# Graph attention: the running maxima in one piece on VectorE with block transposes, and the exponents moved ahead of the last quad's one-hots and sums

## What was changed

The carry across units moves from one partition to a layout that a block transpose of VectorE (32 by 32) can make: tiles of 64 partitions, two rows in use. The four trips over TensorE, the copies out of PSUM and one group of eight filler matmuls (`keep_busy`) are gone, and scores, maxima and what goes into the exponents run on VectorE in one piece ahead of the row products and sums of the turn before. On ScalarE the exponents come ahead of the spread one-hots, both halves of those ahead of the last quad's one-hots, and the next turn's first one-hots (`one_hot(0, ...)`) come behind `picked`. On TensorE the second spread and the turned exponents come ahead of the last quad's sums. One small DMA per turn (`tot_last`) is gone. The core of the diff:

```diff
-        under = ["end", "top", "under"] + (["firsts"] if own_max else []) + ["shrink"]
-        V = (["rescale", "rows0"] + scored + ["rows1", "add0", "add1", "add2", "add3", "col1", "carried", "carry",
-             "add4", "add5", "add6", "add7", "rows2", "begin", "full", "bwd", "rows3",
-             "add8", "add9", "add10", "add11", "col2", "back"] + under
-             + ["add12", "add13", "add14", "add15", "factor"])
-        A = (["ext0", "away1", "hot1", "ext1", "away2", "hot2", "ext2", "far_r0", "hot_r0", "away3", "hot3", "ext3", "far_r1", "hot_r1", "exp", "alphas",
-              "away0", "hot0", "parts", "picked", "own"] + (["selfs"] if own_max else []))
-        M = ["scores", "mm0", "mm1", "mm2", "mm3", "trip1", "mm4", "mm5", "mm6", "mm7", "trip2", "mm8", "mm9", "mm10", "mm11",
-             "trip3", "spread0", "trip4", "mm12", "mm13", "mm14", "mm15", "back_turned", "spread1", "joined"]
+        under = ["top", "under"] + (["firsts"] if own_max else []) + ["shrink"]
+        V = (["rescale", "rows0"] + scored + ["turn1", "carried", "turn2", "full", "bwd", "turn3", "back", "turn4", "carry"] + under
+             + ["rows1", "add0", "add1", "add2", "add3", "rows2", "add4", "add5", "add6", "add7", "rows3",
+                "add8", "add9", "add10", "add11", "add12", "add13", "add14", "add15", "factor"])
+        A = (["ext0", "away1", "hot1", "ext1", "away2", "hot2", "ext2", "exp", "far_r0", "hot_r0", "far_r1", "hot_r1",
+              "away3", "hot3", "ext3", "alphas", "parts", "picked", "away0", "hot0", "own"] + (["selfs"] if own_max else []))
+        M = ["scores", "mm0", "mm1", "mm2", "mm3", "mm4", "mm5", "mm6", "mm7", "mm8", "mm9", "mm10", "mm11",
+             "spread0", "spread1", "back_turned", "mm12", "mm13", "mm14", "mm15", "joined"]
...
-            totf = sb(f"at_totf_{tag}", [1, BUFS, H, STEP], F32, c)
-            totb = sb(f"at_totb_{tag}", [1, BUFS, H, STEP], F32, c)
-            tot_last = sb(f"at_totl_{tag}", [1, BUFS], F32, c)
+            totf = sb(f"at_totf_{tag}", [R, BUFS, 2, STEP + 1], F32, c)
+            totb = sb(f"at_totb_{tag}", [R, BUFS, 2, STEP + 1], F32, c)
...
-                        for w, to in ((0, totf[:, t.slot, :, 1:STEP]), (1, totb[:, t.slot, :, 0:STEP - 1])):
-                            eng.dma_start(to, od["totals"][w:w + 1, bass.ds(t.n * STEP + w, STEP - 1)]
-                                          .rearrange("w (o u) -> w o u", o=1).to_broadcast([1, H, STEP - 1]))\
+                        for w, to in ((0, totf[0:R:SQUARE, t.slot, :, 1:STEP + 1]), (1, totb[0:R:SQUARE, t.slot, :, 0:STEP])):
+                            eng.dma_start(to, od["totals"][w:w + 1, units_of(t)]
+                                          .rearrange("w (o u) -> w o u", o=1).to_broadcast([R // SQUARE, 2, STEP]))\
                                 .then_inc(masks_in[t.slot], 16)
-                        eng.dma_start(tot_last[:, t.slot:t.slot + 1], od["totals"][0:1, bass.ds(t.n * STEP + STEP - 1, 1)])\
-                            .then_inc(masks_in[t.slot], 16)
...
+                    eng.wait_ge(blank, 2)
                     feed_masks(Turn(0, 0))
...
-                    eng.memset(totf[:, :, :, 0:1], -BIG).then_inc(vec, 1)
-                    eng.memset(totb[:, :, :, STEP - 1:STEP], -BIG).then_inc(vec, 1)
+                    eng.memset(totf[:, :, :, :], -BIG).then_inc(blank, 1)
+                    eng.memset(totb[:, :, :, :], -BIG).then_inc(blank, 1)
...
-                            v.did("fwd", eng.tensor_tensor_scan(fwd[:, :], brk, tops_in, -BIG, ALU.add, ALU.max))
-                        else:
-                            v.skip(*scored)
-                        weigh_rows(1)
-                        add(0, 1, 2, 3)
-                        if scores:
-                            eng.wait_ge(mat, m.at("trip1", t))
-                            v.did("col1", copy(eng, line_f[:, :, 1:STEP], row1_h[:, :, 0:STEP - 1]))
-                            done("col1", t)
+                            v.did("fwd", eng.tensor_tensor_scan(fwd[:, ::-1], brk, tops_in, -BIG, ALU.add, ALU.max))
+                            done("fwd", t)
+                            v.did("turn1", eng.transpose(line_f[:, :, 1:STEP + 1], fwd[:, 0:SQUARE].rearrange("r (h u) -> r h u", h=2)))
+                            done("turn1", t)
                             v.did("carried", eng.tensor_tensor_scan(line(run_f[:, :, :]), line(totf[:, t.slot, :, :]),
                                                                     line(line_f[:, :, :]), -BIG, ALU.add, ALU.max))
                             done("carried", t)
-                            v.did("carry", eng.scalar_tensor_tensor(
-                                out=line_f[:, :, 0], in0=run_f[:, :, STEP - 1], scalar=tot_last[:, t.slot:t.slot + 1],
-                                in1=row1_h[:, :, STEP - 1], op0=ALU.add, op1=ALU.max))
-                        else:
-                            v.skip("col1", "carried", "carry")
-                        add(4, 5, 6, 7)
-                        weigh_rows(2)
-                        if scores:
-                            eng.wait_ge(mat, m.at("trip2", t))
-                            v.did("begin", copy(eng, begin[:, :], col2))
-                            done("begin", t)
+                            v.did("turn2", eng.transpose(begin[:, :].rearrange("r (h u) -> r h u", h=2), run_f[:, :, 0:STEP]))
+                            done("turn2", t)
                             v.did("full", eng.tensor_tensor_scan(full[:, :], brk, tops_in, begin[:, 0:1], ALU.add, ALU.max))
                             done("full", t)
                             v.did("bwd", eng.tensor_tensor_scan(bwd[:, ::-1], brk_after, full[:, ::-1], -BIG,
                                                                 ALU.add, ALU.max))
-                        else:
-                            v.skip("begin", "full", "bwd")
-                        weigh_rows(3)
-                        add(8, 9, 10, 11)
-                        if scores:
-                            eng.wait_ge(mat, m.at("trip3", t))
-                            v.did("col2", copy(eng, line_b[:, :, 0:STEP - 1], row3_h[:, :, 1:STEP]))
-                            done("col2", t)
+                            done("bwd", t)
+                            v.did("turn3", eng.transpose(line_b[:, :, 0:STEP], bwd[:, 0:SQUARE].rearrange("r (h u) -> r h u", h=2)))
+                            done("turn3", t)
                             v.did("back", eng.tensor_tensor_scan(
                                 line(run_b[:, :, :])[:, ::-1], line(totb[:, t.slot, :, :])[:, ::-1],
                                 line(line_b[:, :, :])[:, ::-1], -BIG, ALU.add, ALU.max))
-                        else:
-                            v.skip("col2", "back")
-                        if scores:
-                            eng.wait_ge(mat, m.at("trip4", t))
-                            v.did("end", copy(eng, end[:, :], col4))
-                            done("end", t)
+                            done("back", t)
+                            v.did("turn4", eng.transpose(end[:, :].rearrange("r (h u) -> r h u", h=2), run_b[:, :, 1:STEP + 1]))
+                            v.did("carry", copy(eng, line_f[:, :, 0:1], run_f[:, :, STEP:STEP + 1]))
+                            done("turn4", t)
                             v.did("top", eng.tensor_tensor_scan(top[:, ::-1], brk_after, full[:, ::-1], end[:, 0:1],
                                                                 ALU.add, ALU.max))
                             done("top", t)
@@ -1663,10 +1636,16 @@
                                 done("under", t)
                                 v.did("firsts", eng.tensor_tensor(less[:, P:2 * P], less[:, P:2 * P],
                                                                   masks[:, t.slot, FIRST:FIRST + P], ALU.add))
-                            v.did("shrink", eng.tensor_scalar(less[:, EX:EX + 1], begin[:, :], top[:, 0:1], 0.0,
+                            v.did("shrink", eng.tensor_scalar(less[:, EX:EX + 1], begin[:, 0:1], top[:, 0:1], 0.0,
                                                               ALU.subtract, ALU.min))
                         else:
-                            v.skip(*under)
+                            v.skip(*scored, "turn1", "carried", "turn2", "full", "bwd", "turn3", "back", "turn4", "carry", *under)
+                        weigh_rows(1)
+                        add(0, 1, 2, 3)
+                        weigh_rows(2)
+                        add(4, 5, 6, 7)
+                        weigh_rows(3)
+                        add(8, 9, 10, 11)
...
                         reduce(0)
-                        trip(1, "fwd", row1, fwd[:, P - 1:P], R)
                         reduce(1)
-                        trip(2, "carry", col2, line(run_f[:, :, :]), 1)
-                        if scores:
-                            keep_busy(eng, spare, 8)
                         reduce(2)
```

(54 more changed lines are left out.)

## The program it belongs to

```python
def gat_conv(x, src, dst, W, a_src, a_dst, b):          # first call, twice, with self loops
    h = (x @ W).reshape(-1, H, C)
    e = leaky_relu(alpha_s[src] + alpha_d[dst], 0.2)
    m = segment_max(e, dst)
    ex = exp(e - m[dst])
    s = segment_sum(ex, dst)
    alpha = ex / (s[dst] + 1e-16)
    out = segment_sum(h[src] * alpha[:, :, None], dst)
    return out.reshape(-1, H * C) + b
...
# last call: z = s_self[row] + s_neigh[col]; e = where(z > 0, z, 0.2 * z) * edge_weight
# then the same segment softmax and weighted segment sum
...
x = x + gat_twice(layernorm_relu(x)); x = x + dot_attention(layernorm_relu(x))
x = x + edge_network(layernorm_relu(x)); x = x + weighted_attention(layernorm_relu(x))
```

## Where the time went without the edit

| | us |
|---|---|
| median of 3 runs | 7327.53 |
| lowest and highest | 7326.0, 7328.01 |
| the profiled execution's own time | 7330.0 |
| its span | 7328.1 |
| busy: GpSimd | 5852.3 (80%) |
| busy: TensorE | 5165.0 (70%) |
| busy: VectorE | 4981.4 (68%) |
| busy: ScalarE | 3865.2 (53%) |
| gathers of `attend` 0a | from 822.1 to 1987.5 |
| gathers of `attend` 0b | from 2131.6 to 3297.6 |
| gathers of `attend` 3 | from 6079.0 to 7252.7 |
| mean granted TensorE clock | 0.846 |

### Its profile

One profiled execution on the slowest core, in us unless ns is written; L12 is line 12 of the kernel. 1 busy time (PEld: TensorE's weight loads), 2 busy tenths in 40 slices (PEclk: granted clock), 3 DMA queues, 4 the chain that ended last, 5 costly groups with the idle time before them and its releaser, 6 DMA issues. The chain is left out here.

```text
span 7328.1 us, 135855 instructions
## 1 busy us (share of the span) xinstructions
PE 5165.0 (70%) x24924; PEld 3726.2 (51%) x24925; DVE 4981.4 (68%) x11653; ACT 3865.2 (53%) x9075; POOL 5852.3 (80%) x8186
## 2 busy tenths in 40 slices
PE   6562477777737777776777777678888865777775
PEld 6451355555525555554555555456666643444443
DVE  6665466666746666667899999854444465666667
ACT  2340366666626666662555555356666644555654
POOL 0676788888878888886788888778888877888885
PEclk9655688888868888888999999888888877888887
DMA  4222344444324444442777777434444424444443
GB/s 157 71 69 42 101 119 119 119 117 118 101 71 119 117 119 118 118 119 66 205 206 204 202 205 205 117 107 117 117 118 118 117 69 119 118 118 118 118 118 87
DMA packets 581860, 894.75 MB, mean 122 GB/s; under 512 B 308277, under 2 KB 358626, under 8 KB 581366
## 3 DMA queue, kind: packets, MB, share of 16 engines
q0 software_dynamic: 245984, 649.30, 32.1%
q1 hardware_dynamic: 335366, 218.84, 11.0%
q10 hardware_dynamic: 416, 25.60, 1.0%
HBM read 859.36 MB, written 59.47 MB: 125 GB/s over the span
## 5 line engine op out<-in xcount | busy, mean ns | idle before, releaser
L2022 POOL DMA_INDIRECT ad_ring<-tab_qv,ad_idx x808 | 769.6, 952 | 250.4 <-issue 212.6
L2416 POOL DMA_INDIRECT ae_ring<-tab_a,ae_idx x808 | 778.1, 963 | 180.6 <-issue 124.1
L1521 POOL DMA_INDIRECT at_ring<-tab_s,at_idx x808 | 780.9, 966 | 161.8 <-issue 98.6
L1521 POOL DMA_INDIRECT at_ring_0b<-tab_s,at_idx_0b x808 | 773.5, 957 | 139.2 <-issue 107.6
L1521 POOL DMA_INDIRECT at_ring_0a<-tab_s,at_idx_0a x808 | 772.9, 957 | 139.0 <-issue 107.4
L2202 PE MATMUL ad_pk<-node_a,ad_hr 128*128 x1616 | 405.2, 394 | 227.9 <-DVE ad_prod L2099 199.4
L1701 PE MATMUL at_po_0a<-at_rows_0a,at_hot_0a 128*128 128x264 f32 x1616 | 510.5, 469 | 40.0 <-DVE at_begin_0a L112 23.9
L1701 PE MATMUL at_po_0b<-at_rows_0b,at_hot_0b 128*128 128x264 f32 x1616 | 509.4, 469 | 40.0 <-DVE at_begin_0b L112 23.3
L2526 DVE TENSOR_TENSOR ae_pre<-ae_ring,ae_pM 128x1024 f32<-128x1024 f32 x202 | 246.6, 1221 | 422.3 <-DMA ae_ring<-tab_a,ae_idx 216.9
L1701 PE MATMUL at_po<-at_rows,at_hot 128*128 128x260 f32 x1616 | 503.2, 465 | 39.9 <-DVE at_begin L112 24.9
L2566 PE MATMUL ae_pM<-ae_we,ae_featT 64*128 64x256 f32 x1616 | 453.2, 426 | 102.1 <-DVE ae_pre L2526 102.1
(11 more groups left out here) (532 smaller groups left out, 14392.1 us busy)
## 6 DMA issues: line engine op xcount, KB each, us to landing
at_rr_0a<-relrow_d SPq DMA_DIRECT2D x102, 256.0 KB
at_rr_0b<-relrow_d SPq DMA_DIRECT2D x102, 256.0 KB
ad_rr<-relrow_d SPq DMA_DIRECT2D x102, 256.0 KB
at_rr<-relrow_s SPq DMA_DIRECT2D x102, 256.0 KB
ae_feat<-attr_pad SPq DMA_DIRECT2D x808, 32.0 KB
rnk_lrow<-lorow_f SPq DMA_DIRECT2D x98, 256.0 KB
attr_pad<-in_edge_attr_dram ACTq DMA_DIRECT2D x1, 25000.0 KB, 80.0
at_ring_0a<-tab_s,at_idx_0a POOLq DMA_INDIRECT x808
```

The lines of the kernel that those rows point to most:

```text
L1521: eng.indirect_dma_start(out=ring[:, t.slot * STEP + u, :], out_offset=None, in_=table, in_offset=bass.IndirectOffsetOnAxis(ap=idx[:, t.sl ...
L2022: eng.indirect_dma_start(out=ring[:, t.slot * STEP + u, :], out_offset=None, in_=table, in_offset=bass.IndirectOffsetOnAxis(ap=idx[:, t.sl ...
L2416: eng.indirect_dma_start(out=ring[:, k, :], out_offset=None, in_=table, in_offset=bass.IndirectOffsetOnAxis(ap=idx[:, k:k + 1], axis=0))\
```

## Forecast, written ahead of the run

GpSimd's gathers were taken to bound the attend loops, so the steady state changes nothing; at the fourth layer's exposed end, 3 us gained less 2 us lost gives -1 us, hence 7326.5 us, range 7317 to 7335.

## On the chip

Run time went up by 1.0%.

The changed kernel took 7403.34 us (median of 6, 7399.11 to 7407.19) against 7328.23 us before: slower by 75 us, ratio 1.0102 with a 95% interval of 1.0089 to 1.0115. The profiled executions have spans of 7401.7 and 7328.1 us, 73.6 us apart.

What follows compares the result with a forecast made beforehand.

Steps and rivals of the forecast that it cites:

- GpSimd sets the pace at 23.2 us a turn: In the three attend loops: GpSimd's sixteen gathers make a turn of 23.2 us and bound it, from 69 gathers in 100 us.
- The rest of a turn is finished 4.5 us early: Fourth layer: ScalarE waits 4.5 us a turn for gathered scores, so all other work of a turn ends about that early.
- A turn's compute is 17 to 21 us either way: Changed turn in the attend loops: estimated 17 to 21 us of compute, under 23.2, so nothing gained or lost in steady state.
- The chain of maxima gets shorter, a gain: Carry chain with block transposes replacing TensorE trips: shorter, credited with 3 us at the exposed end of the fourth layer.
- The moved one-hots cost 2 us ahead of the score sum: Four one-hots of 0.39 us ahead of the nodes' own parts: next score sum starts about 2 us after its gathers.
- The rival: TensorE idles, its clock falls, a turn passes 23.2 us, 7402 us: Without fillers TensorE's clock falls; 0.5 us over 23.2 in about 150 turns gives 7402 us; chance of slower 0.07.
- The end of the fourth layer: -1 us: Exposed 31.7 us from last gather to last sums: 3 us gained by the shorter chain, 2 us lost to moved one-hots.

## Looking back

### Why the prediction was wrong

It said that nothing changes (7326.5 us, range 7317 to 7335), and the kernel became 75 us slower.

The main cause of the measured outcome: the work of a turn in loops 0a and 0b grew from 20.3 to 23.9 us and passed the 23.1 us in which GpSimd issues a turn's gathers. 0.75 us a turn over some 50 turns is 37 us in each of the two loops, against +40.6 and +37.8 us measured from first gather to last sum. (A turn is 16 units of 128 edges, a quad is four of them. VectorE opens a turn's chain of maxima with the score sum and closes the sums of the turn before by rescaling them.) What stretched the turn most was two things that cost little alone and 2 us together. On TensorE the last quad's matmuls, for which VectorE waits, stood behind the second half of the spread and the turned exponents; and TensorE, idle through the one-piece chain of maxima, ran the matmuls behind it in part at its lower clock. VectorE's stretch from score sum to rescaling (the mean over 40 turns of 0b, 16.5 us before) shows it:

| TensorE's order | clock as it came | clock at full, or raised by fillers |
|---|---|---|
| as changed | 20.1 us | 18.1 us |
| last quad ahead again | 17.9 us | 17.7 us |

The 20.1 us is the changed kernel. The 17.9 us is the changed kernel with that one placing undone, 7337.07 us in all. The 18.1 us is the changed kernel with 28 filler matmuls in TensorE's pause, 7337.61 us in all, in those 11 of its 40 turns whose whole stretch ran at full clock; over all 40 it has 19.4 us, and no run held the clock up throughout. The 17.7 us is the fillers with the orders of TensorE and ScalarE both as before, 7332.46 us in all.

- "GpSimd sets the pace at 23.2 us a turn": right for the kernel before, and still so in the fourth layer after the change (69 gathers in 100 us in both). It was this limit that the change broke in 0a and 0b.
- "The rest of a turn is finished 4.5 us early": wrong, and the step on which all hung. The 4.5 us were read at ScalarE's copy of the gathered scores, in the fourth layer. VectorE stood 4.8 us a turn ahead of the score sum in 0b, but 1.9 us of that stay when nothing is waited for. So its slack was 2.8 us. In the program 15 loads of group numbers stand between the row products and the score sum; that they are these 1.9 us fits, but wasn't tried. 0a and 0b also have less slack than the fourth layer, from which the number was taken (3.2 us there). The changed kernel shows how little ScalarE's wait tells: in 100 us of its fourth layer that copy, now ahead of the moved one-hots, still waited 18.7 us in four turns, while VectorE's gap ahead of four score sums was 8.6 us, 0.2 us a turn more than its least.
- "A turn's compute is 17 to 21 us either way": wrong by its upper end; it became 23.9 us. It was built on VectorE's busy time, which indeed hardly changed (4981 us before, 5012 after, in the whole program). What grew was its waiting: 4.4 us a turn for the sums' matmuls where it was 0.5, a term that the prediction put at nothing. A sum of busy times says what an order can reach at best, not what it does.
- "The chain of maxima gets shorter, a gain": right in itself, of no use. With the four block transposes alone and all else as before, the filler matmuls too, a turn's stretch was 0.6 us shorter (15.9 against 16.5 us). Making the chain one piece, with the orders of the other engines as before, cost 1.9 us (17.8); the group of eight fillers is gone there too, but with 28 fillers it was still 17.7. The new orders added 2.2 us. -0.6 + 1.9 + 2.2 is the whole of the 3.5 us.
- "The moved one-hots cost 2 us ahead of the score sum": not so in the steady state of 0b. The part of the turn from rescaling to score sum was no longer than its least (3.8 us) once the turn was compute bound; in the turn that starts at 2693.61 us the nodes' own parts were there at 2713.8 us, behind the one-hots, and the next score sum started at 2716.95.
- "The rival: TensorE idles, its clock falls, a turn passes 23.2 us, 7402 us", with a chance of 0.07: the outcome was this one and the mechanism largely too, and it was priced too unlikely. What it lacks is the wait for the last quad behind the second spread and the turned exponents, without which the low clock costs 0.1 us. That the price is right nearly to the microsecond is luck, since 0.5 us in 150 turns were assumed and 0.75 us in 100 turns happened. The clock did fall (0.87 to 0.80 from 2400 to 3200 us). The Trainium skill, "TensorE: Matmul & The Clock Gate", section "HAM oscillation — how this bites in real kernels", describes that bursts of matmuls between pauses run at the half rate each time; the trace agrees, with a grant of 0.60 behind a pause of 6.6 us.
- "The end of the fourth layer: -1 us" (3 us for the shorter chain less 2 us for the one-hots): it became 7.3 us longer, 41.3 us against 34.0 from the start of the last gather to the end of the last sum. With the orders of ScalarE and TensorE as before it was 32.8 us: the chain gave 1.2 us, not 3, and the orders took 8.5 us, not 2 (one execution each). In the end no gather sets the pace, and the turns run at the speed of the compute.

Why five quite different edits end within 10 us of the kernel before (7331 to 7338 us): under GpSimd's pace every turn costs the same, so any edit that takes 0.75 us off comes back nearly in full. The total therefore can't rank the causes; the stretch on VectorE does, and the mean of the stretch has to be taken apart by what the clock did in each turn. What stays open is what holds the one-piece chain with old orders at 17.7 us when its clock is high: it waits 1.7 us a turn for sums, 1.2 us more than the kernel before. Nor does a run show why the last quad keeps the full clock in all 40 turns once it stands ahead of the second spread.

### What to carry to other kernels

Where one engine sets the pace and the others have slack, measure the slack on each engine's own chain in the tightest loop, and subtract the gap that remains when nothing is waited for; a change that moves the order eats it without any busy time growing. A small matmul group put in front of others on an in-order engine delays all that hangs on them, and more so when the pause ahead of it has lowered the clock: here the second spread and the turned exponents in front of the last quad cost 2.2 us of a turn, but 0.4 us where the clock was at full. So ask of slow matmuls whether something waits for them, and look at the clock where it waits: the mean clock over the loop was 0.78 with the loss undone and 0.80 with it. And where a limit hides gains, compare stretches and not totals; an edit that brings the total back may have fixed a fifth of the loss.

### What the runs showed of the hardware

- A buffer ring spreads a loss: with three turns of gathers in the ring, a loop that was 0.75 us a turn too slow showed 17 to 20 us in the span of the gathers and another 21 us between the last gather and the last sum. Looking at the gathers alone halves the loss. With the first quad's sums moved ahead of the carry, the span of 0b's gathers was only 2.6 us longer than before (1168.6 us), and the last sum came 60 us after the last gather instead of 36.
- A low TensorE clock costs only where the slow matmuls are waited for. With the orders as before, 28 fillers moved the mean grant from 0.78 to 0.89 of full and took 0.1 us off the stretch; the last quad, which VectorE waits for, ran at full speed without them too. With the changed orders and the same fillers these eight matmuls took 2.05 us in some turns and up to 3.9 us in others, and the stretch went from 18.2 to 20.1 us with them.
- A block transpose of 64 x 32 on VectorE took 0.20 us, as long as one of the copies out of PSUM that it replaced.
